# A gated attention block with experts on one core: activations kept in PSUM, negated means, a re-dealt start and a last chunk handled in quarters

## The chip, the core and the metric

The kernel runs on one core of a Trainium2 chip. Its time is the device time of one execution in microseconds (us). The core's engines are TensorE (PE in the rows, with its weight loads as PEld), VectorE (DVE), ScalarE (ACT), GpSimd (POOL) and SyncE (SP). Each runs its own list of instructions in the order in which they are written; between engines only semaphores order the work. Data lies in SBUF (128 partitions) and in PSUM, eight banks of 128 x 512 float32, which PE, DVE and ACT use here; transfers are issued from the queues of SP, ACT and POOL.

## The reference

The input x is 16 sequences of 128 tokens by 128 features, the context has the same shape. After a layer norm comes cross attention with 16 heads, gated, then a second layer norm and a mixture of experts (top 2 of 8, each 176 wide, and one shared expert):

```python
x = x + jnp.tanh(g_xattn[0]) * xattn(_layernorm(x), ctx, ctx, mask, ...)
h = silu((einsum('td,edh->teh', xf, w1) + b1) * (einsum('td,edh->teh', xf, w3) + b3))
oe = einsum('teh,ehd->ted', h, w2) + b2
y = einsum('te,ted->td', rw, oe)          # rw: softmax scores of the two chosen experts, else 0
z = expert(xf, sw1, sb1, sw3, sb3, sw2, sb2)
x = x + jnp.tanh(g_ffn[0]) * (y + z)      # xf is the second layer norm of x
```

## The kernel before

The order of every engine is written out by hand. Work falls into two stages that overlap at their seam.

**Attention.** Batches are taken in pairs k (0 to 7), in a loop over steps j from -4 to 7 that every engine walks. For pair k, DVE takes mean and variance (`stats1`, L790 and L794), POOL forms the reciprocal root (`scale1`: variance plus epsilon L447, power L449) and normalises (`normalise1`, two instructions L455, subtract the mean and multiply). PE transposes (`turn_xn`, L1055), ACT copies back (L582), PE projects K (L1061) and Q (L1066) (`project_qk`; for pair 0 the K projection stands ahead of the transposes). Q and K are cut into three bf16 parts each: ACT makes the first (`cut_qk0`, L588), DVE the rest and the second (`cut_qk1`, L806, L814, L819), POOL the third (`cut_qk2`, L467, L472). SP stores the parts to a scratch in HBM (`store_parts`, L345) and loads them back in another layout into `stack` (`fill_stack`; for pair 0 `fill_first`, half from SP and half from ACT, L320). Rows of `stack` that must be one are set by DVE (`pad_k`, L783). PE adds masks (L1082) and computes scores (L1106), DVE takes the negated row maxima (`row_max`, L825) and cuts them (L834), they go through PE, ACT and a POOL transfer (`fill_max_rows`, L504) into `stack`, PE computes shifted scores (L1119), ACT takes exp (L610), PE weighs values (L1142), DVE divides (L842, L845), PE projects out (L1173), and DVE adds the residual (`residual`, L852). A second norm (`stats2`, `scale2`, `normalise2`, L859 to L486, on DVE and POOL) and its transposes (L1181) follow a few steps behind. POOL also adds a bias to x (`bias_x`, L460) and cuts expert weights (`cut_weights`, L497). The router is a chain of 23 small DVE operations per group of batches (`route(group, first, last)`, L881 to L920), of which pieces stand between others.

**Experts.** 2,048 tokens are four chunks of 512. The 9 x 176 hidden rows are 13 tiles of 128 rows, so there are 52 tiles n, tile m = n mod 13 of its chunk. For tile n: PE computes the two products of layer 1, three matmuls each (`layer1`: z3, then z1, L1226 to L1228), into one of three pairs of banks (n mod 3); ACT copies z3 with its bias to SBUF (`copy_z3`, L670); DVE multiplies (`gate`, L931: z1 from PSUM, z3 from SBUF); ACT takes silu (`silu`, L736) into `act` in SBUF; DVE multiplies by the routing weights (`weigh`, L1004; a plain copy L1001 at m = 11); ACT rounds the result (`cut_hi`, L741), POOL takes the remainder (`cut_hidden`, L557; DVE for the last two tiles, L1009); and PE does layer 2, three matmuls (`layer2`, L1288, L1289, L1294), four tiles behind layer 1. DVE's order is gate(n), weigh(n-1), and ACT's copy_z3(n), silu(n-1), cut_hi(n-2). The weighed tile `hid` has two slots, so weigh(n) waits for the remainder of n-2. The banks of z1 are free for layer 1 of tile n+3 once gate(n) is done:

```python
for w, o, done, read in ((1, z3_bank[k], s_z3, s_z3_sb), (0, z1_bank[k], s_z1, s_z)):
    need(pe, read, n - Z_RING + 1)
```

At a chunk's end ACT copies the 512 columns of y (L746), PE turns them (four transposes, L1300), DVE adds x (`finish`, L1015) and SP stores (L427).

## Time and profile before

| | us |
|---|---|
| median of 3 runs | 261.19 (258.33 to 265.44) |
| the profiled execution | 257.1 |
| its span, first to last instruction | 255.3 |
| PE busy in the span | 218.4 |
| DVE busy | 199.6 |
| POOL busy | 171.8 |
| ACT busy | 166.8 |

The times are of separate executions; the profiled one is a fourth. Busy time of PE counts matmuls whose ends are modelled and overlap the next one, so PE is read by the distance between the starts of its instructions. In the rows, "idle before, releaser" is what the engine waited for; "PEclk" is the clock granted to PE, as a share of its upper level of 2.4 GHz.

### The profile page before, as it was taken

The numbers are of one execution on the slowest core, as the hardware profiler recorded it, in microseconds if no ns is written. First come the engines' busy times: TensorE is split into PE (matmuls) and PEld (weight loads), VectorE is DVE, ScalarE is ACT, GpSimd is POOL, SyncE is SP. The second block draws the span as 40 slices with busy tenths as digits, with TensorE's granted clock in tenths as the row PEclk, the third lists the DMA queues.
The fourth block names the chain that finished last, engine by engine and source line by source line (L and its number), as shares of the span: only waits on it lengthen the run. The fifth ranks groups of instructions, "written<-read, shape, count | busy, mean of one in ns | idle before, by whom it ended". The sixth has DMA issues, their size and how long they took to land.

```text
span 255.3 us, 5814 instructions
## 1 busy us (share of the span) xinstructions
PE 218.4 (86%) x2024; PEld 153.5 (60%) x2024; DVE 199.6 (78%) x388; ACT 166.8 (65%) x317; POOL 171.8 (67%) x193
## 2 busy tenths in 40 slices
PE   0554789999999989699987999899899999999962
PEld 0232445665676656366765778676688876888631
DVE  6364857898897979973599968799988899889861
ACT  2220137776677757369786879886898877887841
POOL 5983856779999676458459797544577755775730
PEclk9999999999999999989999999999999999999985
DMA  7169666767655463202524332132372543164101
GB/s 218 55 165 267 171 194 180 228 188 215 187 149 148 140 188 84 55 2 64 111 72 113 91 108 79 44 88 94 116 153 70 140 155 103 46 145 142 43 1 42
DMA packets 28663, 30.98 MB, mean 121 GB/s; under 512 B 4345, under 2 KB 20985, under 8 KB 28633
## 3 DMA queue, kind: packets, MB, share of 16 engines
q1 hardware_dynamic: 26848, 29.60, 41.9%
q10 hardware_dynamic: 760, 0.79, 1.2%
q0 software_dynamic: 1024, 0.21, 0.5%
q8 instruction: 16, 0.26, 0.4%
q14 instruction: 15, 0.11, 0.1%
HBM read 25.07 MB, written 4.26 MB: 115 GB/s over the span
## 4 chain that ended last, share of the span: by engine, by line
PE 39%; POOL 25%; DVE 14%; issue 12%; DMA 4%; SPq 2%; POOLq 1%; ACT 1%; DVEq 0%
POOL hid_lo L557 11%; DVE neg_max L825 4%; PE bank L1294 3%; POOL xn L455 3%; PE bank L1288 3%; DVE xin L1004 3%; PE bank L1289 3%; DMA stack<-max_t 2%; PE bank L1142 2%; PE score_banks L1082 2%; POOL stack L504 2%; PE score_banks L1106 2%; DMA xin<-xc 2%; PE score_banks L1228 2%; PE score_banks L1227 2%
## 5 line engine op out<-in xcount | busy, mean ns | idle before, releaser
L557 POOL TENSOR_TENSOR hid_lo<-xin,hid_hi 128x512 fp32r<-128x512 f32 x50 | 71.5, 1436 | 37.2 <-ACT hid_hi L741 34.6
L1004 DVE SCALAR_TENSOR_TENSOR xin<-act,ecols_sb,weight_rows 128x512 f32<-128x512 f32 x44 | 51.1, 1162 | 7.7 <-POOL hid_lo L557 6.5
L825 DVE TENSOR_REDUCE neg_max<-score_banks 128x8 f32<-128x1024 f32 x32 | 39.1, 1220 | 10.4 <-PE score_banks L1106 10.0
L741 ACT ACTIVATE hid_hi<-xin 128x512 fp32r<-128x512 f32 x52 | 32.6, 627 | 15.7 <-DVE xin L1004 14.1
L610 ACT ACTIVATE probs<-prob_banks 128x1024 f32<-128x1024 f32 x32 | 32.5, 1014 | 12.8 <-PE prob_banks L1119 12.8
L504 POOL DMA_DIRECT2D stack<-max_t x32 | 19.9, 623 | 19.5 <-ACT max_t L603 19.1
L736 ACT ACTIVATE act<-stack 128x512 f32<-128x512 f32 x48 | 30.1, 627 | 2.8 <-DVE stack L931 2.5
L1294 PE MATMUL bank<-hid_lo,we_hi 128*128 128x512 f32 x52 | 22.6, 435 | 4.5 <-POOL hid_lo L557 4.0
L1288 PE MATMUL bank<-hid_hi,we_hi 128*128 128x512 f32 x52 | 21.7, 417 | 0.8 <-ACT hid_hi L741 0.7
L1289 PE MATMUL bank<-hid_hi,we_lo 128*128 128x512 f32 x52 | 20.6, 395 | 0.0
L1082 PE MATMUL score_banks<-mask_add,ident_bf 64*64 64x512 bf16 x64 | 14.3, 440 | 6.5 <-DVE neg_max L825 5.1
L1142 PE MATMUL bank<-probs,v_one 128*32 128x128 f32 x512 | 18.1, 285 | 0.6 <-issue 0.5
L1106 PEld LDWEIGHTS score_banks<-stack 48*128 48x128 bf16 x256 | 8.0, 101 | 17.7 <-issue 12.7
L1106 PE MATMUL score_banks<-stack 48*128 48x128 bf16 x256 | 14.2, 237 | 4.0 <-DMA stack<-parts_scratch 4.0
L1294 PEld LDWEIGHTS bank<-hid_lo,we_hi 128*128 128x128 f32 x52 | 10.0, 192 | 12.0 <-POOL hid_lo L557 9.3
L931 DVE SCALAR_TENSOR_TENSOR stack<-score_banks,ecols_sb,stack 128x512 f32<-128x512 f32 (+1 forms) x18 | 13.4, 745 | 4.2 <-ACT stack L670 1.6
L1142 PEld LDWEIGHTS bank<-probs,v_one 128*32 128x32 f32 x512 | 13.6, 113 | 2.4 <-issue 1.3
L931 DVE SCALAR_TENSOR_TENSOR stack<-prob_banks,ecols_sb,stack 128x512 f32<-128x512 f32 (+1 forms) x17 | 12.6, 744 | 2.3 <-issue 1.5
L486 POOL TENSOR_SCALAR xn<-x,mv,rstd 128x128 f32<-128x128 f32 x16 | 13.9, 875 | 0.7
L1082 PE MATMUL score_banks<-mask_swap,ident_bf 64*64 64x512 bf16 x64 | 14.3, 443 | 0.0
L931 DVE SCALAR_TENSOR_TENSOR stack<-bank,ecols_sb,stack 128x512 f32<-128x512 f32 (+1 forms) x17 | 12.6, 744 | 2.1 <-ACT stack L670 0.8
L1119 PE MATMUL prob_banks<-stack 51*128 51x128 bf16 x256 | 13.3, 225 | 1.1 <-DMA stack<-max_t 0.9
(151 smaller groups left out, 579.1 us busy)
## 6 DMA issues: line engine op xcount, KB each, us to landing
weight_rows<-routing_scratch SPq DMA_DIRECT2D x16, 256.0 KB, 3.3
parts_scratch<-qk_parts SPq DMA_DIRECT2D x7, 384.0 KB, 3.2
stack<-parts_scratch SPq DMA_DIRECT2D x14, 192.0 KB
we_in<-experts SPq DMA_DIRECT2D x7, 312.0 KB, 4.1
xin<-xc SPq DMA_DIRECT2D x8, 256.0 KB, 4.2
mask_in<-mk SPq DMA_DIRECT2D x8, 256.0 KB, 3.3
stack<-parts_scratch SPq DMA_DIRECT2D x14, 128.0 KB
weight_rows<-routing_scratch SPq DMA_DIRECT2D x8, 224.0 KB, 3.0
```

Of the source, the lines that this page charges most:

```text
L557: pool.tensor_tensor(hid_lo[:, n % HID_RING], hid[:, n % HID_SLOTS], hid_hi[:, n % HID_RING], ALU.subtract).then_inc(s_hid_lo, 1)
L610: act_e.activation(probs[:, n % PROB_RING], prob_banks[:, :, :], ACT.Exp, scale=QSCALE)\
L736: act_e.activation(act_of(n)[0:k], z[0:k, n % Z_RING], ACT.Silu).then_inc(s_act, 1)
L741: act_e.activation(hid_hi[:, n % HID_RING], hid[:, n % HID_SLOTS], ACT.Copy).then_inc(s_hid_hi, 1)
L825: dve.tensor_reduce(neg_max[:, b % 2, :, 0, G * h:G * h + G], score_banks[:, :, :].rearrange("p g (h k) -> p g h k", h=G), AX.X, ALU.max, ...
L931: dve.scalar_tensor_tensor(z[0:i, k], z1_bank[k][0:i], ecols_sb[0:i, 0, m:m + 1], z3[0:i, k], ALU.add, ALU.mult).then_inc(s_z, 1)
L1004: dve.scalar_tensor_tensor(hid[:, k], act_of(n), ecols_sb[:, 2, m:m + 1], rows_m, ALU.add, ALU.mult).then_inc(s_hid, 1)
L1082: pe.matmul(o[to:to + 64, g, :].rearrange("p (n k) -> p n k", n=G), ident_bf[a:a + 64, a:a + 64], m.rearrange("p (n k) -> p n k", n=1).bro ...
L1142: mm = pe.matmul(value_bank[32 * n:32 * n + 32, h * P:(h + 1) * P], v_one[:, b // 2 % STACK_RING, b % 2, at:at + 32], probs[:, (2 * b + h) ...
L1288: pe.matmul(y_bank[c % 2][:, :], we_hi[:, 2, cols_m], hid_hi[:, k], start=m == 0, stop=False)
L1289: pe.matmul(y_bank[c % 2][:, :], we_lo[:, 2, cols_m], hid_hi[:, k], start=False, stop=False)
L1294: pe.matmul(y_bank[c % 2][:, :], we_hi[:, 2, cols_m], hid_lo[:, k], start=False, stop=m == TILES - 1)\
```

## The change

- silu writes over its own z1 bank in PSUM (`act_of`), and `weigh` reads it there; the bank is handed back to PE by `s_hid` (the weighing done) in place of `s_z` (the gate done). The three buffers `act` go.
- POOL computes a negated mean (`nmean1`, `nmean2`), one more instruction for each norm of each pair, and normalising is add and multiply in place of subtract and multiply.
- For pair 0 DVE does what POOL did: the normalising and the third parts of Q and K (`first_parts`). `pad_k` writes all 128 partitions in one instruction; DVE keeps the one for ring slot 0, POOL takes those of slots 1 and 2 and the memsets of `last_rows` and `act_last`.
- PE's first projection waits for the weights' transfer alone (`s_w`); the identity is now the third transfer of ACT's queue, the columns the second. ACT cuts K of pair 0 ahead of the copy of the transposed x.
- SP loads x of pair 3 and the mask of pair 2 at the start. (The mask's load waits for the mask operation of pair 0 on DVE.)
- At step 6 DVE does `route(0, 8, 12)` ahead of the residual and `route(0, 13, 22)` later, before (8, 14) and (15, 22).
- The last chunk goes in quarters of 128 columns through ACT, PE (each quarter into another bank), DVE and SP.

```diff
-            return act_last[:] if n % TILES == TILES - 1 else act[:, n % Z_RING]
+            return act_last[:] if n % TILES == TILES - 1 else z1_bank[n % Z_RING]
...
+        def normalise1(eng, k):
+            eng.wait_ge(s_rstd1, k + 1)
+            need(eng, s_xn_t, k)
+            for i in range(2):
+                eng.tensor_scalar(xn[:, i, :], xin[:, k % XIN_RING, i, 0:D], nmean1[:, i:i + 1], rstd1[:, i:i + 1],
+                                  ALU.add, ALU.mult).then_inc(s_xn, 1)
+        def pad_k(eng, n, done):
+            eng.memset(stack[:, n, 1].rearrange("p h t -> p (h t)").bitcast(F32), BF16_ONES).then_inc(done, 1)
...
             load_x(2)
+            load_x(3)
+            load_mask(2)
...
-            store_result(CHUNKS - 1)
+            for t in range(CHUNK // P):
+                b = B - CHUNK // P + t
+                sp.wait_ge(s_result, CHUNKS + t)
+                sp.dma_start(out[b * P:(b + 1) * P, :], x1[:, b, :]).then_inc(s_out, 16)
...
                 pool.tensor_scalar(var1[:], mv1[:, k % 2, :, 1], EPS, None, ALU.add).then_inc(s_var1, 1)
-                pool.wait_ge(s_var1, k + 1)
+                pool.tensor_scalar(nmean1[:], mv1[:, k % 2, :, 0], -1.0, None, ALU.mult).then_inc(s_var1, 1)
+                pool.wait_ge(s_var1, 2 * k + 2)
...
                 if j == FIRST_STEP + 1:
+                    cut_qk0(0, (1,))
                     copy_xn_t(0)
-                    cut_qk0(0)
+                    cut_qk0(0, (0,))
...
-                need(act_e, s_hid, n - Z_RING + 1)
+                if n % TILES == TILES - 1:
+                    need(act_e, s_hid, n - TILES + 1)
...
-            copy_y(CHUNKS - 1)
+            for t in range(CHUNK // P):
+                act_e.activation(y_t[:, t * P:(t + 1) * P], y_bank[(CHUNKS - 1) % 2][:, t * P:(t + 1) * P], ACT.Copy,
+                                 scale=tanh_g[:, 1:2]).then_inc(s_y_sb, 1)
...
+            def first_parts(w):
+                rest_qk(0, w)
+                dve.wait_ge(s_rest1, 2 - w)
+                dve.tensor_copy(qk_parts[:, 0, 1 + 3 * w], qk_rest[:, w]).then_inc(s_part1, 1)
+                dve.wait_ge(s_part1, 2 - w)
+                dve.tensor_tensor(qk_parts[:, 0, 2 + w], qk_rest[:, w], qk_parts[:, 0, 1 + 3 * w],
+                                  ALU.subtract).then_inc(s_parts, 1)
...
                 if j == 6:
-                    route(0, 8, 14)
+                    route(0, 8, 12)
...
                 if j == 6:
-                    route(0, 15, 22)
+                    route(0, 13, 22)
...
-            finish(CHUNKS - 1)
+            for t in range(CHUNK // P):
+                dve.wait_ge(s_y_t, CHUNKS + t)
+                x1_t = x1[:, B - CHUNK // P + t, :]
+                dve.tensor_tensor(x1_t, last_bank[t][:, 0:D], x1_t, ALU.add).then_inc(s_result, 1)
...
-                for w, o, done, read in ((1, z3_bank[k], s_z3, s_z3_sb), (0, z1_bank[k], s_z1, s_z)):
+                for w, o, done, read in ((1, z3_bank[k], s_z3, s_z3_sb), (0, z1_bank[k], s_z1, s_hid)):
                     need(pe, read, n - Z_RING + 1)
...
-            pe.wait_ge(s_first, N_FIRST)
+            pe.wait_ge(s_w, 16)
```

Line numbers differ between the two programs, so rows of each stand apart. DVE's first instructions before (BN_STATS and BN_AGGR are the statistics, `qk_rest` and `qk_parts` the cutting of K and Q):

```order
L783 MEMSET stack 32x1024 x4
L790 BN_STATS bn<-xin 128x6 x2
L794 BN_AGGR mv<-bn 128x2 x2
L800 TENSOR_SCALAR mask_add<-mask_in 128x512
L790 BN_STATS bn<-xin 128x6 x2
L794 BN_AGGR mv<-bn 128x2 x2
L806 SCALAR_TENSOR_TENSOR qk_rest<-bank,cols_sb,qk_parts 128x256
L819 CAST qk_parts<-qk_rest 128x256
```

DVE's first instructions now:

```order
L333 MEMSET stack 128x1024
L805 BN_STATS bn<-xin 128x6 x2
L809 BN_AGGR mv<-bn 128x2 x2
L328 TENSOR_SCALAR xn<-xin,nmean,rstd 128x128 x2
L805 BN_STATS bn<-xin 128x6 x2
L809 BN_AGGR mv<-bn 128x2 x2
L821 SCALAR_TENSOR_TENSOR qk_rest<-bank,cols_sb,qk_parts 128x256
L833 CAST qk_parts<-qk_rest 128x256
L835 TENSOR_TENSOR qk_parts<-qk_rest,qk_parts 128x256
L815 TENSOR_SCALAR mask_add<-mask_in 128x512
```

Three of the four memsets are gone from in front of the first statistics, the normalising of pair 0 stands in between, and the mask operation moved behind K's parts.

DVE at step 6 before, from the last row maxima ahead of the router's piece (L852 is the residual):

```order
L825 TENSOR_REDUCE neg_max<-score_banks 128x2x4
L899 TENSOR_TENSOR r_pick<-r_pick,rows_sb 128x32
L901 TENSOR_REDUCE r_max<-r_pick 128x4
L903 TENSOR_TENSOR r_sel<-r_pick,r_max 128x32
L905 SCALAR_TENSOR_TENSOR r_bias<-r_sel,r_bias 128x32
L895 TENSOR_REDUCE r_max<-r_bias 128x4
L897 TENSOR_TENSOR r_pick<-r_bias,r_max 128x32
L899 TENSOR_TENSOR r_pick<-r_pick,rows_sb 128x32
L852 SCALAR_TENSOR_TENSOR x<-bank,tanh_g,x 128x256
L825 TENSOR_REDUCE neg_max<-score_banks 128x2x4
```

The same place now:

```order
L920 TENSOR_TENSOR r_sel<-r_pick,r_max 128x32
L922 SCALAR_TENSOR_TENSOR r_bias<-r_sel,r_bias 128x32
L912 TENSOR_REDUCE r_max<-r_bias 128x4
L869 SCALAR_TENSOR_TENSOR x<-bank,tanh_g,x 128x256
L842 TENSOR_REDUCE neg_max<-score_banks 128x2x4
L851 TENSOR_TENSOR neg_max<-neg_max 128x2x8 x2
L859 RECIPROCAL recip<-bank 128x16
L862 TENSOR_TENSOR attn<-bank,recip 128x128
L914 TENSOR_TENSOR r_pick<-r_bias,r_max 128x32
L916 TENSOR_TENSOR r_pick<-r_pick,rows_sb 128x32
```

The second choice's comparison and product (L897, L899, now L914, L916) moved from ahead of the residual to behind the next row maxima and a division.

## Rows read from the trace of the kernel before

**Rows 1.** Windows: stretch, length, busy PE, PEld, DVE, ACT, POOL, PEclk, DMA share, GB/s.

```profile
46.00:82.00 36.00, 33.91 (x605) 22.41 (x596) 31.36 (x74) 25.07 (x52) 32.57 (x44) 1.00 0.67 186
...
107.50:111.00 3.50, 3.50 (x56) 2.61 (x52) 3.25 (x13) 1.38 (x3) 1.14 (x2) 0.53 0.01 2
...
164.00:182.00 18.00, 16.90 (x79) 12.13 (x78) 17.31 (x34) 13.11 (x23) 9.39 (x7) 1.00 0.39 113
182.00:236.00 54.00, 53.25 (x241) 42.65 (x242) 46.58 (x53) 44.61 (x80) 36.80 (x26) 1.00 0.43 114
```

**Rows 2.** Timeline of the start: start, length, engine, line, operation, idle before.

```profile
5.48 0.49 DVE L790 BATCH_NORM_STATS2 bn<-xin 128x6 f32<-128x128 f32 x2
...
7.72 1.59 POOL L455 TENSOR_SCALAR xn<-xin,mv,rstd 128x128 f32<-128x128 f32 x2
...
13.22 0.78 POOL L472 TENSOR_TENSOR qk_parts<-qk_rest,qk_parts 128x256 bf16<-128x256 f32 x1 [0.23 <-DVE qk_parts L819]
...
16.15 2.48 ACTq L320 DMA_DIRECT2D stack<-parts_scratch  x6
...
21.85 0.61 PE L1106 MATMUL score_banks<-stack 48*128 48x128 bf16 x8 [4.04 <-DMA stack<-parts_scratch]
...
25.56 0.48 DVE L790 BATCH_NORM_STATS2 bn<-xin 128x6 f32<-128x128 f32 x2 [1.83 <-DMA xin<-xc]
```

**Rows 3.** DMA issues of the first 0.8 us: size, us to landing.

```profile
xin<-xc SPq DMA_DIRECT2D x1, 256.0 KB, 3.8
```

**Rows 4.** Timeline around step 6, DVE, POOL and PE.

```profile
101.16 1.08 PE L1142 MATMUL bank<-probs,v_one 128*32 128x128 f32 x32
...
102.77 1.97 DVE L897 TENSOR_TENSOR r_pick<-r_bias,r_max 128x32 f32<-128x32 f32 x1
103.09 1.51 POOL L497 TENSOR_TENSOR we_lo<-we_in,we_hi 128x624 fp32r<-128x624 f32 x1
...
105.91 0.41 PE L1181 MATMUL bank<-ident_sb,xn 128*128 128x128 f32 x2 [1.55 <-DVE x L852]
...
108.79 1.94 PE L1142 MATMUL bank<-probs,v_one 128*32 128x128 f32 x32
```

**Rows 5.** Timeline of POOL: small and normalising operations.

```profile
18.48 0.61 POOL L542 TENSOR_SCALAR bo_gated<-rows_sb,tanh_g 128x128 f32<-128x128 f32 x1
...
60.05 0.24 POOL L447 TENSOR_SCALAR var<-mv 128x2 f32<-128x2 f32 x1
```

**Rows 6.** Groups: busy us, mean ns, idle before with releaser.

```profile
L557 POOL TENSOR_TENSOR hid_lo<-xin,hid_hi 128x512 fp32r<-128x512 f32 x50 | 71.5, 1436 | 37.2 <-ACT hid_hi L741 34.6 <-PE bank L1294 2.6
L1004 DVE SCALAR_TENSOR_TENSOR xin<-act,ecols_sb,weight_rows 128x512 f32<-128x512 f32 x44 | 51.1, 1162 | 7.7 <-POOL hid_lo L557 6.5 <-ACT act L736 1.1
...
L931 DVE SCALAR_TENSOR_TENSOR stack<-score_banks,ecols_sb,stack 128x512 f32<-128x512 f32 (+1 forms) x18 | 13.4, 745 | 4.2 <-ACT stack L670 1.6 <-PE score_banks L1228 1.2 <-ACT stack L667 0.8
```

**Rows 7.** Line L1004 alone: ns least, median and most.

```profile
L1004 DVE SCALAR_TENSOR_TENSOR xin<-act,ecols_sb,weight_rows x44: 733/1121/1794, 128.3 to 242.2; 128x512 f32<-128x512 f32 x44
```

**Rows 8.** Timeline of PE, last matmul of a tile, first and last of seven.

```profile
188.81 0.40 PE L1294 MATMUL bank<-hid_lo,we_hi 128*128 128x512 f32 x1
...
201.21 0.39 PE L1294 MATMUL bank<-hid_lo,we_hi 128*128 128x512 f32 x1
```

**Rows 9.** Waits of PE from 126 to 244 us: total, times, longest.

```profile
PE bank L1294 <- POOL hid_lo L557: 3.2, 7, 0.7
PE bank L1181 <- DVE x L852: 1.6, 2, 1.1
```

**Rows 10.** Timeline of the end.

```profile
242.25 1.66 DVE L1004 SCALAR_TENSOR_TENSOR xin<-act,ecols_sb,weight_rows 128x512 f32<-128x512 f32 x1 [0.51 <-POOL hid_lo L557]
...
246.17 0.75 DVE L1004 SCALAR_TENSOR_TENSOR xin<-act_last,ecols_sb,last_rows 128x512 f32<-128x512 f32 x1 [1.27 <-POOL hid_lo L557]
...
249.69 0.69 ACT L746 ACTIVATE y_t<-bank,tanh_g 128x512 f32<-128x512 f32 x1 [2.11 <-PE bank L1294]
...
250.43 1.12 PE L1300 MATMUL bank<-ident_sb,y_t 128*128 128x128 f32 x4 [0.78 <-ACT y_t L746]
251.58 0.69 DVE L1015 TENSOR_TENSOR x<-bank,x 128x512 f32<-128x512 f32 x1 [3.27 <-PE bank L1300]
```

More of the change, by code:

```diff
@@ L399, in _ @@
                     swap_mask(j + 3)
-                if j < -1 and 3 <= j + 5 < PAIRS:
-                    load_x(j + 5)
-                if 2 <= j + 5 < PAIRS:
+                if 3 <= j + 5 < PAIRS:
                     load_mask(j + 5)
@@ L464, in cut_qk2 @@
             def cut_qk2(k):
[L465 to L473 removed]
+                pool.wait_ge(s_part1, k + 2)
+                pool.tensor_tensor(qk_parts[:, k % 2, 2:4], qk_rest[:], qk_parts[:, k % 2, 1:5:3], ALU.subtract)\
+                    .then_inc(s_parts, 1)
             def scale2(k):
@@ L485, in normalise2 @@
                 for i in range(2):
-                    pool.tensor_scalar(xn2[:, i, :], x1[:, 2 * k + i, :], mv2[:, k % 2, i, 0:1], rstd2[:, i:i + 1],
-                                       ALU.subtract, ALU.mult).then_inc(s_xn2, 1)
+                    pool.tensor_scalar(xn2[:, i, :], x1[:, 2 * k + i, :], nmean2[:, i:i + 1], rstd2[:, i:i + 1],
+                                       ALU.add, ALU.mult).then_inc(s_xn2, 1)
             def cut_x(k):
@@ L533, in _ @@
                     scale1(j + 4)
-                    normalise1(j + 4)
+                    if j + 4:
+                        normalise1(pool, j + 4)
+                if j == FIRST_STEP + 1:
+                    pad_k(pool, 1, s_pad_k)
+                    pad_k(pool, 2, s_pad_k)
                 if batch_exists(2 * j + 2):
                     fill_max_rows(2 * j + 2)
-                if pair_exists(j + 3):
+                if pair_exists(j + 3) and j + 3:
                     cut_qk2(j + 3)
@@ L546, in _ @@
                     bias_x(2)
+                    pool.memset(last_rows[:], 1.0).then_inc(s_ones, 1)
+                    pool.memset(act_last[:], 0.0).then_inc(s_rest, 1)
                 if j == LAST_STEP:
@@ L936, in _ @@
                     divide(2 * j - 2)
[L937 to L940 removed]
+                if FIRST_STEP + 1 < j < 0:
                     add_of_mask(j + 3)
@@ L1338, in _ @@
                     turn_y(c - 1)
-            turn_y(CHUNKS - 1)
+            pe.wait_ge(s_result, CHUNKS - 1)
+            for t in range(CHUNK // P):
+                pe.wait_ge(s_y_sb, CHUNKS + t)
+                pe.transpose(last_bank[t][:, 0:P], y_t[:, t * P:(t + 1) * P], ident_sb[:]).then_inc(s_y_t, 1)
 def kernel(**inputs):
```

86 lines of the change are left out of this document (32 added, 54 removed).

## The prediction, made before the changed kernel ran

> **What bounds the kernel now.** I read the windows first, to see which engine is full in which stretch. From 46 to 82 us PE is busy for 33.91 of 36 us, POOL for 32.57 and DVE for 31.36 [rows 1]: attention in its steady state has three nearly full engines, so relief of one alone buys little there, and a load on POOL can cost. From 182 to 236 PE is busy for 53.25 of 54 us: the experts run at PE's own pace, and how fast DVE is decides nothing. That pace is the distance between last matmuls of tiles, six tiles in 201.21 - 188.81 = 12.40 us, 2.07 us a tile [rows 8], nine matmuls of 0.23 us. In between, from 164 to 182, DVE is busy for 17.31 of 18 us [rows 1]; there DVE sets the pace. So the change can pay at five places: the start, one stall at step 6, the DVE-bound part of the experts, the last tiles, and the last chunk's way out.
>
> The groups come next. Weighing (L1004) takes 1,162 ns on average where the gate (L931), the same kind of instruction over the same 128x512, takes 745 [rows 6]. The line alone tells why an average misleads: 733 ns at the least, 1,794 at the most [rows 7]. The gate reads one input from PSUM; weighing reads two from SBUF and has neighbours on POOL, whose remainder (L557) averages 1,436 ns [rows 6]. The sharpest case is a router operation of 32 columns, L897: it takes 1.97 us and ends when POOL's 1.51 us L497, begun at 103.09, has ended [rows 4]. I read that as two engines excluding one another when DVE has two inputs in SBUF.
>
> **The start.** DVE's first statistics begin at 5.48 us behind four memsets [rows 2], though x of pair 0, issued at 0.7, has landed 3.8 us later, at 4.5 [rows 3]. With one memset they begin at 4.5: 1.0 saved. Behind them POOL forms the root with one instruction more, 0.24 as L447 [rows 5]: 0.2 lost. The normalising, 1.59 us on POOL [rows 2], is two 128x128 instructions on DVE; the nearest row is L790, two statistics over the same shape in 0.49: 1.1 saved. Transposes, copy and Q projection stay. Then the third part, 0.78 on POOL plus a hop of 0.23 [rows 2], is one DVE instruction of about 0.45: 0.4 saved. Q's parts are ready 2.3 us earlier, near 11.7 in place of 14.0. The loads from scratch began at 16.15 [rows 2], so SP's half can begin near 13.8. ACT's half cannot: it stands behind the cutting of pair 1, which hangs on POOL's normalising of pair 1 and comes out near 14.7, 1.45 us earlier than before. The first scores waited until 21.85 for these transfers, which shared the queues with a mask of 256 KB that now went ahead; that size took 3.8 us alone among others [rows 3], and I give 1.2 us for its absence. The start thus gains 2.65 at the scores. Next is x of pair 3: its statistics waited 1.83 us for the transfer until 25.56 and held up a row maximum [rows 2]; loaded early, that is another 1.15. **Start: 3.8 us**, bounds 2.6 (ACT's half alone decides, 1.45 + 1.15) and 5.0 (the transfers gain the whole 2.3 and the mask's time). The memsets given to POOL lie in its idle time before 20 us; uncovered they would cost four times about half to one us. SP's early mask load waits for the mask operation on DVE, and K's store is queued behind it; Q's parts come later still and hide it.
>
> **Step 6.** DVE ran L897 from 102.77 to 104.74, and the residual behind it released PE's L1181 only at 105.91, after 1.55 us of idle PE [rows 4]. Then the granted clock was 0.53 from 107.5 to 111 us [rows 1], close to 1.2 GHz instead of 2.4, and 32 matmuls of L1142 took 1.94 us in place of 1.08 [rows 4]. In the change L897 and the next product stand behind the row maxima, where POOL had nothing to do. Gained: 1.85 us of waiting, and 1.15 for the clock (0.86 in L1142, a third of that in the scores beside it). **3.0 us**, bounds 1.5 (another two-input operation, such as the cutting of the maxima, runs into L497, and the clock falls anyway) and 3.5.
>
> **POOL's norms.** Each norm gets one more small instruction, 0.24 us in row L447 [rows 5]. Five of them (pairs 4 to 6 of the first norm, 0 and 1 of the second) lie in the stretch where POOL is full: +1.2. Whether add and multiply is faster than subtract and multiply no row says. Unchanged, it stays near 0.8 each (1.59 for two [rows 2]); the nearest row with another form is L542, one multiplication over the same shape in 0.61 [rows 5], which would give back 5 x 2 x 0.18 = 1.8. I take the middle and write **0**, bounds +1.3 and -1.3, since PE's own fill (33.91 of 36) caps a gain.
>
> **The experts.** With z1's bank as the source, weighing has the gate's form, PSUM and SBUF; I price it at the gate's 745 ns: 0.42 us less for each of 44, 18 us of DVE's time. Most of it lies beside PE. What reaches the end is PE's idle time that DVE and POOL cause. From 126 to 244 PE waits 3.2 us for POOL's remainder in seven waits, with a longest of 0.7, and 1.1 of the 1.6 us for the residual [rows 9]. Each such wait hides 0.16 more, since a matmul shown as 0.39 is followed after 0.23: 3.2 + 1.1 + 8 x 0.16 = 5.6. The loop that makes them is short: weigh, round, remainder, and the slot is free for the tile after next; 1.16 to 1.79, 0.63 and 1.44 plus queueing give about two periods of 2.07, while 0.75 + 0.63 + 1.3 leaves over one microsecond. One wait of some 0.8 us follows two table loads of ACT and I leave it in. **4.7 us**, bounds 2.0 (the residual and half the waits stay) and 5.6. ACT writing PSUM has no row; its reads of PSUM run at the speed of its reads of SBUF within 0.05 us, ACT is not full, and I take nothing.
>
> The Trainium skill speaks against this edit: "VectorE: DVE Perf Modes" (the section on the TRN2 errata) gives a PSUM source a fixed cost of 120 cycles against 58 for SBUF. That would be 65 ns more for each weighing, an estimate from that page, and not less. The row agrees only in direction, by 12 ns, the gate's 745 against weighing's least, 733 [rows 6, 7]. Its "GPSIMD Engine Reference" (Specifications) says that GpSimd shares its SBUF interfaces with VectorE and contends with VectorE instructions of two SBUF inputs; L897 [rows 4] agrees.
>
> **The last tiles.** PE alone would be through with layer 2 at 244.6 (five tiles of 0.69 us behind the last layer 1 at 241.2); its last matmul ends at 249.65, where ACT's copy starts [rows 10]. Between lie weighings of 1.66 us at 242.25 and one that waits 1.27 us for POOL at 246.17 [rows 10]. With 0.75 for each and 1.3 on POOL the chain gate, copy, weigh, round, remainder of the last tiles comes out at 246.9: **2.7 us**, bounds 1.0 (slots still chain the remainders) and 3.5 (PE also keeps its clock).
>
> **The way out.** Copy 0.69, transposes 1.12, addition 0.69 [rows 10] stand one behind the other: 2.58 us with hops. In quarters the last one is through after four short copies (about 0.9), one transpose (0.3) and one addition (0.3): 1.1 gained; four issues of about 0.42 us on SP take back 0.6; smaller transfers land up to 0.7 earlier. **1.2 us**, bounds 0.4 and 1.9.
>
> **Sum.** 3.8 + 3.0 + 0 + 4.7 + 2.7 + 1.2 = 15.4 us, against the profiled execution's 257.1: 241.7. The median of the runs before is 261.19, 4.1 above it, with runs from 258.3 to 265.4; the profiled one lies under all three. I expect the runs of the change to stand to its profile likewise: 245.8.
>
> **Rivals.**
> 1. *The bank held longer stalls PE (slower).* Layer 1 of tile n+3 now waits for weigh(n), not gate(n). At full pace z1 of tile n is ready 3 x 2.07 - 0.69 = 5.5 us before its bank is wanted again. Weigh(n) stands behind gate(n+1), so it ends 2.07 + 2 x 0.75, with a hop 3.65 us after it: 1.85 us of slack. Against it: that slack. For it: DVE's stretch from 164 to 182, where router operations add 1.0 a tile. If DVE falls behind by more than 1.85 us, PE waits each tile; at 2.6 a tile as in that stretch, 40 tiles cost 21 us, and 257.1 + 21 - 8 (start, step 6, way out) + 4.1 = 274. Chance 0.05.
> 2. *The swap does not do what it says:* weighing stays at 1.16 us because something else than the SBUF input lengthens it. Then experts and tail gain nothing, 7.4 us are missing: 253. Against it are L897 and the gate. Chance 0.08.
> 3. *The gains arrive in part:* the stalls in the experts move to ACT's table loads or PE's turns, and the start is bound by ACT's half. 2.6 + 2 + 0 + 2 + 1 + 0.6 = 8.2 less: 253. For it: three engines near full. Chance 0.17.
> 4. *POOL pays:* nmean costs 1.3 or more in attention, and new meetings of DVE's two-input operations with POOL's, such as L897's, appear elsewhere and eat another 8: 254 to 261, about the old time. Such meetings depend on timing alone. Chance 0.08.
>
> The forecast has 0.62. The range takes in the bounds of rivals 2 and 3 and the large end of the sum (20.8 less, 240): 240 to 255. A measurement here can tell about 2%, 5.2 us. Faster by more than that, below 256, is the forecast with rivals 2, 3 and a part of 4: 0.91; the same 0.05; slower 0.04.
>
> **What would show it.** Weighing near 750 ns with little spread, and POOL's remainder near 1.3 us with it; the first scores near 19 us and no wait for x of pair 3; L914 of the change (the moved comparison) at 0.2 us and no second stretch at the lower clock; PE's waits for POOL nearly gone between the two stages' seam and the last tiles, no wait of a z1 matmul for a weighing; the last copy starting some 2.7 us closer to the last layer 1. The prediction is wrong if weighing keeps its length, if POOL's normalising grows, or if PE shows new waits for DVE in layer 1.

## The result, and the profile after

| | before | after |
|---|---|---|
| median of four runs | 260.85 us (258.33 to 265.44) | 248.92 us (247.55 to 252.22) |
| profiled execution, its span | 257.1, 255.3 us | 247.55, 245.7 us |

The ratio is 0.956 (95% interval 0.945 to 0.966): faster by 11.9 us. Predicted were 245.8 us in a range of 240 to 255. Between the two profiles 9.6 us lie, where the sum said 15.4. Medians are of all executions of a kernel, while ratios leave out those more than 1.5% above its fastest one, so the two can differ by some tenths of a per cent.

The windows of the profile after, same columns as [rows 1]:

```profile
46.00:82.00 36.00, 32.73 (x580) 21.87 (x573) 29.06 (x70) 24.11 (x51) 30.01 (x49) 1.00 0.65 181
107.50:111.00 3.50, 2.18 (x39) 1.42 (x38) 3.04 (x7) 1.07 (x3) 1.45 (x4) 1.00 0.02 4
164.00:182.00 18.00, 17.23 (x92) 13.09 (x91) 13.95 (x27) 13.89 (x25) 9.87 (x8) 1.00 0.52 122
182.00:236.00 54.00, 54.00 (x239) 43.56 (x237) 38.35 (x55) 46.20 (x81) 34.66 (x26) 1.00 0.46 107
```

DVE has fallen from 17.31 to 13.95 of 18 us and from 46.58 to 38.35 of 54: weighing is short. Behind step 6 the granted clock is 1.00 where it was 0.53. In attention PE is less busy, not more (32.73 for 33.91 of 36 us): it waits 1.75 us there for a transfer, of which more below.

Weighing and POOL's remainder (lines by themselves: ns least, median, most; the second is the tile that still reads SBUF twice, the third POOL's remainder), for [rows 6, 7]:

```profile
L1020 DVE SCALAR_TENSOR_TENSOR xin<-score_banks,ecols_sb,weight_rows x15: 734/742/752, 125.4 to 232.5; 128x512 f32<-128x512 f32 x15
L1020 DVE SCALAR_TENSOR_TENSOR xin<-act_last,ecols_sb,last_rows x4: 752/752/1634, 153.1 to 238.2; 128x512 f32<-128x512 f32 x4
L569 POOL TENSOR_TENSOR hid_lo<-xin,hid_hi x50: 1282/1307/1617, 127.0 to 236.8; 128x512 fp32r<-128x512 f32 x50
```

The timeline of the start, for [rows 2]:

```profile
4.54 0.49 DVE L805 BATCH_NORM_STATS2 bn<-xin 128x6 f32<-128x128 f32 x2 [2.62 <-DMA xin<-xc]
6.83 0.60 DVE L328 TENSOR_SCALAR xn<-xin,nmean,rstd 128x128 f32<-128x128 f32 x2 [1.58 <-POOL rstd L466]
10.76 1.84 POOL L333 MEMSET stack<- 128x1024 f32 x2
11.00 1.75 DVE L833 CAST qk_parts<-qk_rest 128x256 bf16<-128x256 f32 x1
15.35 4.93 ACTq L322 DMA_DIRECT2D stack<-parts_scratch  x6
20.42 0.61 PE L1126 MATMUL score_banks<-stack 48*128 48x128 bf16 x8 [3.36 <-DMA stack<-parts_scratch]
22.21 0.47 DVE L805 BATCH_NORM_STATS2 bn<-xin 128x6 f32<-128x128 f32 x2
```

Everything up to the rounding L833 is as early as predicted. That one took 1.75 us beside POOL's memsets of the K paddings; the same line took 0.32 at 8.46. So the scores came 1.4 us earlier, not 2.65. The six loads of a queue also take 4.9 us to issue for 2.5 before, and pair 0 now goes into the interleaved rows of the later pairs, for which six loads took 4.42 us to issue in the kernel before too; the sum had no term for that. X of pair 3 was there in time, and the second row maximum came at 23.57 for 26.18: 2.6 us ahead.

Step 6, for [rows 4] (L922 is the last router operation with two inputs ahead of the residual L869, L914 the moved one behind it):

```profile
101.91 0.19 DVE L922 SCALAR_TENSOR_TENSOR r_bias<-r_sel,r_bias 128x32 f32<-128x32 f32 x1
102.51 0.48 DVE L869 SCALAR_TENSOR_TENSOR x<-bank,tanh_g,x 128x256 f32<-128x256 f32 x1 [0.19 <-PE bank L1193]
102.66 1.53 POOL L503 TENSOR_TENSOR we_lo<-we_in,we_hi 128x624 fp32r<-128x624 f32 x1
105.52 0.18 DVE L914 TENSOR_TENSOR r_pick<-r_bias,r_max 128x32 f32<-128x32 f32 x1
105.95 1.08 PE L1162 MATMUL bank<-probs,v_one 128*32 128x128 f32 x32
```

No stall, and L1162 keeps 1.08 us. But DVE's last operation with two SBUF inputs ends only 0.56 us before POOL's remainder begins at 102.66.

PE's waits from 126 to 240 us, for [rows 9]: the seven waits for POOL are down to one, in the last tiles, and layer 1 waits for weighing three times.

```profile
PE score_banks L1246 <- DVE xin L1020: 0.8, 1, 0.8
PE bank L1201 <- DVE x L869: 0.6, 1, 0.6
PE bank L1314 <- POOL hid_lo L569: 0.6, 1, 0.6
PE bank L1246 <- DVE xin L1020: 0.6, 1, 0.6
PE bank L1314 <- DVE hid_lo L1025: 0.5, 1, 0.5
PE prob_banks L1246 <- DVE xin L1020: 0.4, 1, 0.4
```

The end, for [rows 10]:

```profile
238.12 0.50 PE L1314 MATMUL bank<-hid_lo,we_hi 128*128 128x512 f32 x1 [0.63 <-POOL hid_lo L569]
238.20 0.75 DVE L1020 SCALAR_TENSOR_TENSOR xin<-act_last,ecols_sb,last_rows 128x512 f32<-128x512 f32 x1 [1.30 <-POOL hid_lo L569]
239.61 0.50 PE L1314 MATMUL bank<-hid_lo,we_hi 128*128 128x512 f32 x1 [0.53 <-DVE hid_lo L1025]
240.41 0.49 PE L1314 MATMUL bank<-hid_lo,we_hi 128*128 128x512 f32 x1
240.94 1.14 ACT L796 ACTIVATE y_t<-bank,tanh_g 128x128 f32<-128x128 f32 x4 [1.32 <-PE bank L1314]
242.10 2.01 SPq L455 DMA_DIRECT2D out<-x  x4
```

Along the timeline of one profile against the other, the 9.6 us build up in this way. The change is 2.6 ahead at the second row maximum, and 0.4 at the twenty-ninth (100.52 before, 100.10 after). 1.0 went between the sixth and the seventh (3.96 us apart for 3.00), 1.8 between the eleventh and the twelfth (49.15 to 53.37, before 50.53 to 52.90), while PE waited for the transfer of a row maximum, issued from 45.00:

```profile
50.76 0.40 PE L1139 MATMUL prob_banks<-stack 51*128 51x128 bf16 x8 [1.75 <-DMA stack<-max_t]
```

The step of 3.96 us goes with the pace of PE. These are the score matmuls of the seventh row maximum, in before and in the change:

```profile
40.04 0.40 PE L1106 MATMUL score_banks<-stack 48*128 48x128 bf16 x8
```

```profile
38.40 0.61 PE L1126 MATMUL score_banks<-stack 48*128 48x128 bf16 x8
```

They still take 0.61 us in the change, at a granted clock of 0.50 from 30 to 38 us and 0.64 to 40. Of the thirteen profiles (one of 397 us, below, apart) four have the long form there, and in those four the step is 3.96 or 3.97 us; in the nine others it is 2.8 to 3.2. The recorded clock does not tell them apart: in before all matmuls of this kind up to 36.8 us took 0.61 as well, with the record at 1.00.

Then 3.3 were gained at the first layer-2 tile (133.25, 129.92), so 2.9 at and behind step 6; 3.7 up to tile 47 (242.17, 235.11); 1.5 in the last four tiles (249.02, 240.41); 1.0 behind them.

### The profile page after: what moved, and what is told of

It reads as the page before. It is cut to its first block, busy times and chain, and to the rows that moved or that the text cites. A ratio compares the mean times of both kernels' runs of the same rounds, so it can differ in the third digit from the quotient of the medians.

```text
span 245.7 us, 5792 instructions
## 1 busy us (share of the span) xinstructions
PE 213.4 (87%) x2024; PEld 152.3 (62%) x2024; DVE 176.5 (72%) x388; ACT 166.8 (68%) x320; POOL 157.3 (64%) x209
## 4 chain that ended last, share of the span: by engine, by line
PE 29%; POOL 24%; issue 20%; DVE 13%; DMA 7%; ACT 4%; ACTq 1%; POOLq 1%; DVEq 0%
POOL hid_lo L569 22%; DVE neg_max L842 5%; PE score_banks L1102 4%; PE score_banks L1126 3%; DMA stack<-max_t 3%; PE bank L1162 3%; PE prob_banks L1102 2%; PE prob_banks L1139 2%; PE bank L1086 2%; DVE qk_rest L821 2%; DMA xin<-xc 2%; PE bank L1080 1%; PE bank L1193 1%; DMA stack<-parts_scratch 1%; DVE xin L1020 1%
## 5 line engine op out<-in xcount | busy, mean ns | idle before, releaser
L569 POOL TENSOR_TENSOR hid_lo<-xin,hid_hi 128x512 fp32r<-128x512 f32 x50 | 66.0, 1320 | 39.4 <-ACT hid_hi L756 38.3
L1314 PE MATMUL bank<-hid_lo,we_hi 128*128 128x512 f32 x52 | 20.8, 401 | 1.2 <-POOL hid_lo L569 0.6
L948 DVE SCALAR_TENSOR_TENSOR stack<-prob_banks,ecols_sb,stack 128x512 f32<-128x512 f32 (+1 forms) x17 | 12.7, 747 | 8.3 <-PE prob_banks L1248 5.8
L948 DVE SCALAR_TENSOR_TENSOR stack<-bank,ecols_sb,stack 128x512 f32<-128x512 f32 (+1 forms) x17 | 12.7, 748 | 7.7 <-PE bank L1248 5.1
L1162 PE MATMUL bank<-probs,v_one 128*32 128x128 f32 x512 | 17.3, 276 | 0.5 <-issue 0.5
L1162 PEld LDWEIGHTS bank<-probs,v_one 128*32 128x32 f32 x512 | 13.0, 109 | 2.1 <-issue 1.1
L1102 PEld LDWEIGHTS score_banks<-mask_add,ident_bf 64*64 64x64 bf16 x64 | 3.8, 107 | 16.5 <-issue 9.4
L683 ACT ACTIVATE stack<-score_banks,ecols_sb 128x512 f32<-128x512 f32 x16 | 11.0, 684 | 4.4 <-PE score_banks L1248 4.4
L1246 PE MATMUL score_banks<-x_hi,we_hi 128*128 128x512 f32 x32 | 13.1, 411 | 0.8 <-DVE xin L1020 0.8
L1246 PE MATMUL bank<-x_hi,we_hi 128*128 128x512 f32 x32 | 13.0, 407 | 0.6 <-DVE xin L1020 0.6
```

Source lines behind the costliest of these rows:

```text
L569: pool.tensor_tensor(hid_lo[:, n % HID_RING], hid[:, n % HID_SLOTS], hid_hi[:, n % HID_RING], ALU.subtract).then_inc(s_hid_lo, 1)
L948: dve.scalar_tensor_tensor(z[0:i, k], z1_bank[k][0:i], ecols_sb[0:i, 0, m:m + 1], z3[0:i, k], ALU.add, ALU.mult).then_inc(s_z, 1)
L1102: pe.matmul(o[to:to + 64, g, :].rearrange("p (n k) -> p n k", n=G), ident_bf[a:a + 64, a:a + 64], m.rearrange("p (n k) -> p n k", n=1).bro ...
L1162: mm = pe.matmul(value_bank[32 * n:32 * n + 32, h * P:(h + 1) * P], v_one[:, b // 2 % STACK_RING, b % 2, at:at + 32], probs[:, (2 * b + h) ...
L1246: pe.matmul(o, we_hi[:, w, cols_m], x_hi[:, tok], start=True, stop=False)
L1314: pe.matmul(y_bank[c % 2][:, :], we_hi[:, 2, cols_m], hid_lo[:, k], start=False, stop=m == TILES - 1)\
```

## The experiments

The comparison itself first. The kernel before was run once more as if it were a change:

> The kernel before again, for a second profile of it. What it is about: from the second row maximum to the twenty-ninth the profile of before takes 74.3 us (26.18 to 100.52) and silu into PSUM alone 74.4, but the six versions of the change profiled so far without a stall there 75.7 to 78.0, also the one that starts as late as before (77.2). Theory 1 (the executions differ by how late the small transfers of the row maxima and the stack loads land in the second to fifth pair, and the one profile of before was a lucky one: its 257.1 us lie 3 under the median of 260.2): this profile shows 75 to 78 us for the stretch, with PE waits of over 1 us for such transfers, and a time of 259 to 261. Theory 2 (something in the change lengthens attention): 74.3 us again.

Its ratio to before is 1.008 (1.004 to 1.011). Two identical kernels thus differ by 0.8% here, more than the interval allows; differences below 2 us are not read from times. Its profile took 260.2 us, 76.1 from the second row maximum to the twenty-ninth (26.50 to 102.61) where the first profile of before took 74.3. It has a wait that the other has not, and the long form at the seventh row maximum (3.97 us behind the sixth, the record of the clock at 1.00):

```profile
41.12 0.61 PE L1106 MATMUL score_banks<-stack 48*128 48x128 bf16 x8
...
64.23 0.40 PE L1119 MATMUL prob_banks<-stack 51*128 51x128 bf16 x8 [1.39 <-DMA stack<-max_t]
```

So theory 1 holds in the numbers, but half of it only in the cause: of the 1.8 us 1.0 is PE's slower pace at the seventh row maximum, the rest late small transfers. The profile on which my sum stood was a quick one.

**Silu into PSUM alone.** The kernel before with this, and layer 1 waiting on `s_hid`:

```
-        return act_last[:] if n % TILES == TILES - 1 else act[:, n % Z_RING]
+        return act_last[:] if n % TILES == TILES - 1 else z1_bank[n % Z_RING]
```

> The kernel before with one part of the change: silu writes into z1's PSUM bank, weighing reads it there, layer 1 waits for the weighing. Theory 1 (the part stands by itself): weighing 742 ns, and from the first layer-2 tile to the last 110.5 us in place of 115.8, since all that differs there between the two kernels is this part; the whole 5 to 6 us faster than before, ratio 0.977 to 0.981. Theory 2 (the experts gained through POOL's faster normalising of pairs 6 and 7, or through the early start): the stretch takes over 113 us and the ratio is above 0.985.

Ratio 0.977 (0.971 to 0.982): 6.1 us. First to last layer-2 tile: 134.61 to 244.32, 109.7 us for 115.8 before. Weighing:

```profile
L1004 DVE SCALAR_TENSOR_TENSOR xin<-bank,ecols_sb,weight_rows x15: 735/742/751, 132.1 to 238.1; 128x512 f32<-128x512 f32 x15
```

Theory 1: weighing takes the 742 ns expected, and the stretch is 0.8 us shorter still than the 110.5. The same three waits for weighing (0.8, 0.6, 0.4) are there: they belong to this part.

**Silu back in SBUF**, the change with those lines undone, twice:

> The changed kernel with one part undone: silu writes to a tile in SBUF again, and layer 1 of tile n+3 waits for the gate of tile n and no longer for its weighing. Theory 1 (weighing with two SBUF inputs is what costs): weighing goes back from 742 ns to between 1,100 and 1,200 on average with single ones of 1.6 us and more, POOL's remainder from 1,320 to about 1,430, and PE waits for POOL in the experts again. From the first layer-2 tile to the last the changed kernel took 110.5 us (129.92 to 240.41) and the one before 115.8 (133.25 to 249.02); I expect 115 to 116 and the whole 5 us slower than the change, near 1.02 of it. Theory 2 (the held bank costs much of what the shorter weighing gives): the three waits of a z1 matmul for a weighing, 2.3 us in all at 156.7, 159.6 and 169.4, vanish and are worth more than the waits for POOL that come back; the kernel is then less than 2.5 us slower than the change.

> The change with silu back in SBUF once more, since the profile of the first run of it has TensorE at 1.2 GHz from start to end and tells nothing of the waits. Theory 1 (two SBUF inputs): weighing 1,100 to 1,200 ns with single ones near 1.7, POOL's remainder near 1,430, from the first layer-2 tile to the last 115 to 116 us in place of 110.5, and the whole 5 us slower than the change; the runs of the first showed 7.5 us by the medians, so further stalls than those of before are to be seen, in the last tiles or near the router's last steps. Theory 2 (chance of the first session): 254 us.

Ratios to before 0.991 (0.987 to 0.996) and 0.986 (0.982 to 0.991), medians 256.4 and 256.5: 7.5 us above the change's, and by the ratios 8 to 9: more than either theory said. One more execution took 301.9 us at a granted clock of 0.68. In the second profile weighing (L1020) is as before, and so is the remainder (1,452 ns on average):

```profile
L1020 DVE SCALAR_TENSOR_TENSOR xin<-act,ecols_sb,weight_rows x44: 734/1130/1797, 126.1 to 242.4; 128x512 f32<-128x512 f32 x44
```

Its waits of PE from 126 to 245 us:

```profile
PE bank L1314 <- POOL hid_lo L570: 3.2, 7, 0.7
PE bank L1201 <- DVE x L869: 2.1, 1, 2.1
```

The seven waits for POOL are back to the digit, and the residual of pair 6 is late by 2.1 us, behind a router operation of 1.29 us (133.71) and a weighing of 1.80 (135.82); the clock then fell to 0.78 from 136 to 142. With that the stretch took 118.1 us (131.15 to 249.23), not 115 to 116. And in step 6 the meeting was back although the split stood as in the change:

```profile
98.64 0.40 PE L1126 MATMUL score_banks<-stack 48*128 48x128 bf16 x8 [0.37 <-DMA stack<-parts_scratch]
100.88 2.63 DVE L922 SCALAR_TENSOR_TENSOR r_bias<-r_sel,r_bias 128x32 f32<-128x32 f32 x1
101.26 1.52 POOL L504 TENSOR_TENSOR we_lo<-we_in,we_hi 128x624 fp32r<-128x624 f32 x1
104.27 0.41 PE L1201 MATMUL bank<-ident_sb,xn 128*128 128x128 f32 x2 [1.71 <-DVE x L869]
```

A stack load 0.37 us late set DVE back against POOL: L922 begins 0.38 us ahead of the remainder and is held, where in the change it begins 0.75 ahead and is free.

**The split undone**: `route(0, 8, 14)` and `route(0, 15, 22)` in the change.

> The changed kernel with the router's operations cut as before: steps 8 to 14 ahead of the residual in step 6, 15 to 22 behind. Theory 1 (the meeting of the 32-column operation with POOL's remainder of a weight slice is a matter of place): one of the operations takes about 2 us again, PE is idle some 1.5 us before the transpose of the second norm, the granted clock falls for about 3 us, and the seam (first layer-2 tile, 129.9 in the change) comes 2.5 to 3 us later; whole: 1.010 to 1.013 of the change. Theory 2 (a matter of moments): POOL is ahead now because its normalising takes 0.45 instead of 0.80 us each, the remainder and the router operation no longer overlap, all steps of the router take 0.2 us, and the time is that of the change within 0.5 us.

Median 251.6, ratio 0.972 (0.966 to 0.978), 2.7 us above the change. The version with the paddings moved, which ran beside it and keeps the change's split, had 247.7 (below), 3.9 less. Theory 1, with another operation as the victim, L922:

```profile
101.09 2.13 DVE L922 SCALAR_TENSOR_TENSOR r_bias<-r_sel,r_bias 128x32 f32<-128x32 f32 x1
101.55 1.52 POOL L503 TENSOR_TENSOR we_lo<-we_in,we_hi 128x624 fp32r<-128x624 f32 x1
```

L922 stands ahead of the residual in both splits, so this one profile doesn't show what the split does: DVE was 0.3 us late here, with PE waiting 0.21 us for a stack load, and L922 begins 0.46 us ahead of the remainder. The other profiles do show it. In all four with the old split and no such delay (before twice, silu in PSUM alone, the start alone) it is the moved comparison that meets POOL: it begins 0.3 us ahead of the remainder and takes 1.96 or 1.97 us, while the operation that is L922 in the change begins 0.76 us ahead and goes free. Of the eight profiles with the change's split at full clock six have the same timing, with L922 0.75 us ahead, and go free; in the two others, the one above and that of the late loads, L922 is 0.38 us ahead and is hit. So the split takes the comparison out of POOL's way, and about 0.4 us of lateness puts the next operation into it.

**The norms**: `ALU.subtract` with the mean, no `nmean`, everywhere.

> The changed kernel with the norms as before: subtract and multiply by the mean and the root, no negated mean (all fifteen on POOL and the first pair on VectorE). Theory 1 (my term of 0): POOL's normalising goes back from about 0.45 us to about 0.80 for each of the two batches, one instruction of 0.24 goes: POOL is 0.46 us a pair busier, and in attention, where PE and DVE are as full, the seam moves by less than 1 us and the whole by less than 1. Theory 2 (POOL's relief is part of what was gained): the seam comes 1.5 us or more later than 129.9, with new waits of PE for xn or of SyncE for the third parts. The two tiles gone, the addresses are those of before: if they set the pace in the experts, 2.067 us a tile, else 2.085.

Median 248.6, ratio 0.958 (0.952 to 0.964); seam at 130.32. Groups of the two:

```profile
L326 POOL TENSOR_SCALAR xn<-xin,mv,rstd 128x128 f32<-128x128 f32 x14 | 11.4, 818 | 0.8
```

```profile
L328 POOL TENSOR_SCALAR xn<-xin,nmean,rstd 128x128 f32<-128x128 f32 x14 | 6.3, 456 | 0.8
L464 POOL TENSOR_SCALAR nmean<-mv 128x2 f32<-128x2 f32 x8 | 2.0, 254 | 0.7
```

Each pair costs POOL 0.72 us less in two normalisings and 0.25 more, and the time does not move by anything that the runs can tell: theory 1.

**The paddings moved** from POOL at 10.76 us to DVE behind `cut_qk1(1)`:

```
-                    pad_k(pool, 1, s_pad_k)
-                    pad_k(pool, 2, s_pad_k)
...
                     cut_qk1(1)
+                    pad_k(dve, 1, s_pad_k)
+                    pad_k(dve, 2, s_pad_k)
```

> The changed kernel with the two paddings of the K rows that POOL wrote at 10.76 us (0.92 each) moved to VectorE behind its parts of pair 1 (from 16 us, where it is idle). Theory 1 (POOL's memsets held up VectorE's rounding, L833, which took 1.75 us in place of 0.33): the rounding takes 0.33 us, the third part of pair 0 is ready at 11.8 in place of 13.2, SyncE's loads from the scratch begin near 13.9 in place of 15.35, and the first scores come 1 us earlier, near 19.4. Theory 2 (it was not the memsets): rounding still takes over 1.5 us. As to the end: if attention's pace hides an earlier start, as the change's profile suggests (2.6 us ahead at the second row maximum, 0.16 ahead at the eighteenth), the whole is within 1 us of the change; if it passes through, 1 us faster.

```profile
11.21 0.29 DVE L830 CAST qk_parts<-qk_rest 128x256 bf16<-128x256 f32 x1
18.50 0.61 PE L1125 MATMUL score_banks<-stack 48*128 48x128 bf16 x8 [2.90 <-DMA stack<-parts_scratch]
```

The rounding takes 0.29 us, and the scores come 1.9 us earlier. The memsets were the cause. The rounding has one input, from SBUF: my reading that only operations of two SBUF inputs are held was too narrow. The Trainium skill ("Advanced Engine Details and Errata", VectorE Performance Modes) says that copies and casts from SBUF to SBUF can run in a mode with a second port, which is shared with GpSimd, and that such instructions and GpSimd's block each other; the rows agree (1.75 and 0.29 us). Of the 1.9 us nothing sure is left at the end: median 247.7, ratio 0.952 (0.944 to 0.961).

**Late loads**: x of pair 3 and the mask of pair 2 back behind pair 0's parts.

> The changed kernel with x of pair 3 and the mask of pair 2 loaded where they were before (behind pair 0's parts) and not at the start. Theory 1 (my start term, 1.2 us for the queues free of the mask and 1.15 for x of pair 3): the first scores are not 1.4 us ahead of before but about level with it, DVE waits over 1 us for x of pair 3 between the first two row maxima, and the second row maximum comes near 26.0 in place of 23.57. Theory 2 (the transfers at the start hinder as much as they help, SyncE's and ScalarE's six issues taking 4.9 us each with them): the first scores come as early as 20.4. As to the whole: if attention gives 2.2 of the 2.6 us back, under 1 us slower than the change.

```profile
25.53 0.48 DVE L805 BATCH_NORM_STATS2 bn<-xin 128x6 f32<-128x128 f32 x2 [3.35 <-DMA xin<-xc]
102.89 0.40 PE L1126 MATMUL score_banks<-stack 48*128 48x128 bf16 x8 [0.78 <-DMA stack<-parts_scratch]
105.14 2.63 DVE L922 SCALAR_TENSOR_TENSOR r_bias<-r_sel,r_bias 128x32 f32<-128x32 f32 x1
```

Half of each theory: the first row maximum as early as in the change (20.95 for 21.07), so the mask cost the scores nothing; the second at 26.15 for 23.57, all of it x of pair 3. Median 252.7, ratio 0.969 (0.961 to 0.977), 3.8 us above the change and not under 1: in this profile (254.1, the slowest of its six) the late start was kept to the end, and a stack load 0.78 us late brought the meeting of step 6 on top.

**The start alone**, in the kernel before:

> The kernel before with the start part of the change alone: one padding ahead of the first statistics, the first pair normalised by VectorE (subtract and multiply) and its third parts on VectorE, the first projection waiting for its weights alone, x of pair 3 and the mask of pair 2 loaded at the start, paddings and ones on POOL. Silu, the norms, the router's split and the last chunk are those of before. Theory 1 (the start's gain passes through attention in most executions): the second row maximum at 23.5 in place of 26.18, and the median 2.5 to 3.5 us below that of before, ratio 0.987 to 0.990; with 3.8 predicted. Theory 2 (attention gives it back): ratio above 0.995. In either case the router's comparison at step 6 meets POOL's remainder as before, since nothing there is changed.

Second row maximum at 22.95; median 257.8, 1.6 us below before's 259.3 beside it; by the ratio, 0.987 (0.981 to 0.993), 3.4 us. Its profile (260.1, the slowest of its six runs) keeps nothing of it at the twenty-ninth row maximum (101.22). The runs lie in two clusters, 254.6 to 256.5 and 259.0 to 260.1, and theory 1 stands on the three of the lower one.

**Weights sooner**: in the version with the paddings moved, SyncE's `load_weights(j + 1)` ahead of `store_parts(j + 3)`.

> The version with the paddings on VectorE, and in SyncE's queue the load of the expert weights (312 KB) issued ahead of the store of the Q and K parts, for which SyncE waits up to 2.2 us, in place of behind it. Theory 1 (attention gives an early start back because a row maximum's small transfer runs beside parts, weights, x and stack loads that are issued within 3 us): the transfer lands in under 3.2 us each time, PE's wait of 1.2 to 1.8 us for it in the second or third pair is gone, and the eighteenth row maximum, 70.5 in the version without this, comes 1 to 1.5 us earlier. Theory 2 (such a wait comes of the stack loads themselves or of the queue that POOL feeds): a wait of over 1 us remains, and the eighteenth row maximum stays at 70.5 or is later, since the parts' store now stands behind 312 KB more.

The late row maximum's transfer shrank to 0.34 us of waiting, and a stack load came late in its place:

```profile
46.98 0.40 PE L1138 MATMUL prob_banks<-stack 51*128 51x128 bf16 x8 [0.34 <-DMA stack<-max_t]
53.57 0.40 PE L1125 MATMUL score_banks<-stack 48*128 48x128 bf16 x8 [1.97 <-DMA stack<-parts_scratch]
```

Median 249.5. Theory 2: a wait of over 1 us remained, and the row maximum that stood at 70.5 came at 72.1. In this profile the order in the queue changed which transfer was late, not whether one was. From the second row maximum to the twenty-ninth, and PE's waits for transfers between 40 and 100 us:

| | stretch, us | waits, us |
|---|---|---|
| before, first and second profile | 74.3, 76.1 | 0.9, 1.6 |
| silu into PSUM alone | 74.4 | 0.9 |
| the change | 76.5 | 1.8 |
| split undone, silu back in SBUF | 75.7, 75.8 | 2.1, 2.0 |
| norms, late loads | 77.0, 77.2 | 1.6, 1.7 |
| paddings moved, weights sooner | 77.2, 78.0 | 2.4, 2.9 |
| two tiles moved, both improvements (below) | 76.9, 77.4 | 2.8, 2.6 |
| start alone | 78.3 | 2.2 |

**Two tiles moved.** A tile takes PE 2.085 us in the change but 2.067 before and in silu alone. The change with `nmean1` and `nmean2` allocated last:

> The changed kernel with nothing different but the place of two tiles: the two new ones of the negated means (8 bytes a partition each) are laid out behind all others, so that the tiles PE reads in the experts (x_hi, x_lo, hid_hi, hid_lo) stand where they stood in SBUF without them, 16 bytes lower. What it is about: in the middle of the experts a tile takes 2.07 us before and with silu into PSUM alone, but 2.085 in the change and in the two versions of it run so far (230 and 232 ns a matmul). Theory 1 (the addresses): the pace returns to 2.067 a tile, from the first layer-2 tile to the last 109.7 us as with silu into PSUM alone, in place of 110.5. Theory 2 (something else in the change, such as its instruction stream): 2.085 a tile and 110.5 us. The whole differs by 0.8 us at most, less than the runs can tell; the profile's tile times decide.

Last matmuls of the same seven tiles, in the change and then in this version:

```profile
183.50 0.39 PE L1314 MATMUL bank<-hid_lo,we_hi 128*128 128x512 f32 x1
...
196.02 0.39 PE L1314 MATMUL bank<-hid_lo,we_hi 128*128 128x512 f32 x1
```

```profile
183.59 0.40 PE L1314 MATMUL bank<-hid_lo,we_hi 128*128 128x512 f32 x1
...
195.99 0.40 PE L1314 MATMUL bank<-hid_lo,we_hi 128*128 128x512 f32 x1
```

12.52 and 12.40 us: 2.087 and 2.067 a tile. The stretch took 110.0 us for 110.5. With the subtracting norms, which have no such tiles, it is 2.067 too. All seven profiles with the tiles behind the others or without them have 2.067, all six others 2.08 to 2.09. Theory 1; the whole (247.9, ratio 0.955, 0.950 to 0.961) can't tell.

**Both improvements together:**

> The two improvements together: paddings of the second and third stack on VectorE behind its parts of pair 1, and the tiles of the negated means behind all others. Theory 1 (each stands by itself): first row maximum at 19.1, pace 2.067 us a tile in the experts; 1.2 us from the first and 0.6 from the second below the change, near 247.0 where the change has 248.9, ratio to before 0.949 to 0.951. Theory 2 (attention's late transfers or the router's meeting at step 6 take the first back): the time of the tiles alone, 247.9, ratio 0.955.

Median 248.4, ratio 0.960 (0.956 to 0.965). The first row maximum came at 19.33 and a tile took 2.067, but three late transfers (1.01, 0.31, 1.28 us of waiting) ate the start. Theory 2: no version here is shown to beat the change.

## Why the prediction was right, and where it missed

**The whole.** 245.8 predicted, 248.9 measured; the direction and the two largest places (experts with last tiles, step 6) are borne out. But the sum of 15.4 us on the profile was 5.8 too large for the two profiles, and the step from profile to median, "the runs of the change stand to its profile likewise", hid part of it. It failed: before's profile lay 3 to 4 us under its median, the change's 1.4. That the forecast still came within 3.1 us is in part luck, since this error of 2.7 us (4.1 assumed, 1.4 found) ran against that of the sum. Against the second profile of before, 260.2, the change's is 12.7 us shorter: half of the 5.8 is the choice of the profile.

**Start, 3.8.** The start alone gave 3.4 by the ratio (1.8 to 5.0), 1.6 by the medians and 3.2 at the second row maximum in its profile; in the change it was 2.6 there. The step that failed is "the memsets given to POOL lie in its idle time": idle for POOL, but DVE's rounding stood beside them and lost 1.4 us. The term "1.2 us for the absence" of the mask is not borne out: without the early loads the first row maximum comes as early. X of pair 3 was worth 2.6, not 1.15, between late loads and the change. (The upper bound of 5.0 adds up to 4.65 from its terms.) What I had no term for is that attention gives an early start back in some executions, through transfers that come late in the second to fifth pair and, in four profiles, through 1.0 us of slower matmuls at the seventh row maximum. That these waits happen is shown, also in the kernel before; why they are longer in the versions that start early (1.6 to 2.9 us against 0.9 to 1.6) is not, since late loads has 1.7 as well.

**Step 6, 3.0.** 2.9 between the two profiles; by the split undone 2.7 against the change, 3.9 against the version beside it. The reason holds for six of eight profiles: the moved comparison was in POOL's way and is out of it. In the two others 0.4 us of lateness brings a meeting back, as rival 4 has it. The clock's share was priced wrong. From the twenty-ninth row maximum to the first layer-2 tile the four profiles with the old split took 32.7 to 35.1 us, with the clock at 0.50 for 3 us in the quickest and 10 in the slowest, and the 1.15 us for the clock was read from the quickest. And the clock doesn't hang on the meeting alone: it also fell to 0.50 for some 3 us, near 110, in two of the six profiles without one (weights sooner, both improvements), which took 31.8 and 31.7 us where the four others took 29.8 to 30.3. Why it fell in those two is open.

**POOL's norms, 0.** The time is as predicted, the price was not: add and multiply takes 0.45 us, below my bound of 0.61, so five norms free 2.3 us of POOL's time. It bought nothing that the runs can tell; PE's waits there were for transfers and DVE, none for POOL.

**Experts, 4.7.** 3.7 in the change, 4.5 with silu alone. Weighing is 742 ns for 745 predicted, the waits for POOL are gone before the last tiles. Mis-sized were two things: rival 1's waits do come, three of them for 1.8 us (2.3 with the hidden part), all behind a two-input operation that POOL held or a table load of ACT, without running away; and 0.5 to 0.8 us of pace for the place of two tiles. On a PSUM source the Trainium skill's 120 cycles against 58 ("VectorE: DVE Perf Modes", the TRN2 errata) would add 65 ns by estimate; measured are 742 against 733 to 735 for the free two-SBUF form, so the trace goes with the row, not the rule.

**Last tiles, 2.7.** 1.5 in both kernels with silu in PSUM. The step that failed is the chain that was to end at 246.9. It still waits at each link: 0.63 for POOL's remainder, 0.53 for DVE's, and the last weighing stands 1.30 us until POOL frees its slot (rows of the end above). Shorter weighing gains little in a chain that hangs on POOL's 1.3 us and two slots.

**The way out, 1.2.** From the last matmul's start to the end: 6.3 and 5.8 us in the two profiles of before, 6.3 with the start alone, 5.7 with silu alone; 5.3 to 5.6 in the nine with quarters. About 0.6, inside the bounds, by these profiles; no version with the quarters alone was run; the four issues of SyncE take 2.01 us, 0.50 each for the 0.42 assumed.

**The rivals.** 2 is refuted by the length of weighing. 3, gains in part, is the nearest to what the profiles show (9.6 of 15.4).

## What to carry to other kernels

Give a DVE operation its input from PSUM where GpSimd is busy beside it: 0.4 us less for each of 44 was worth 6 us, in a stretch where DVE seemed to have time. An idle slot of GpSimd is not free if DVE works from SBUF at that moment. An order that just keeps two engines apart needs slack: here 0.4 us of a late transfer used it up. And before a sum of small terms is laid on one profile, set that profile beside the spread of the runs: here identical programs differed by 1.8 us in one stretch of attention alone.
